# A four-layer stack with a scan: the prologue reordered, dt stored by halves, and new orders of work

**Trace summary.** One profiled execution on the slowest core, in us unless ns is written; L12 is line 12 of the kernel. 1 busy time (PEld: TensorE's weight loads), 2 busy tenths in 40 slices (PEclk: granted clock), 3 DMA queues, 4 the chain that ended last, 5 costly groups with the idle time before them and its releaser, 6 DMA issues.

```text
span 877.4 us, 11888 instructions
## 1 busy us (share of the span) xinstructions
PE 756.0 (86%) x4242; PEld 585.5 (67%) x4242; DVE 630.2 (72%) x1117; ACT 480.9 (55%) x808; POOL 447.0 (51%) x345
## 2 busy tenths in 40 slices
PE   4757576789987899998999999989988998998685
PEld 2433254458756787677767777878768787887574
DVE  3487868898889788888888788978987754462112
ACT  2375645576556767447656657656646443433332
POOL 4288949876748557456765556637254610100100
PEclk9688767979998999999979999999998998999898
DMA  6364725444425434243444423423342000000000
GB/s 205 120 191 144 204 65 163 139 125 121 133 72 156 135 113 114 85 133 97 120 109 133 149 66 110 111 83 96 97 121 60 14 25 1 1 25 1 0 25 25
DMA packets 50863, 85.23 MB, mean 97 GB/s; under 512 B 6274, under 2 KB 13556, under 8 KB 50804
## 3 DMA queue, kind: packets, MB, share of 16 engines
q1 hardware_dynamic: 46580, 80.27, 32.0%
q10 hardware_dynamic: 4224, 4.19, 1.4%
HBM read 76.06 MB, written 8.39 MB: 96 GB/s over the span
## 4 chain that ended last, share of the span: by engine, by line
PE 70%; DVE 12%; ACT 8%; POOL 5%; issue 4%; DMA 1%; SPq 1%; DVEq 0%; POOLq 0%; ACTq 0%
PE gb L1113 13%; PE gb L1165 11%; PE gb L883 8%; PE gb L885 7%; PE gb L884 7%; DVE hst L1378 5%; PE ys L970 4%; PE pb L883 3%; PE gb L997 3%; PE pb L885 2%; PE pb L884 2%; PE gb L1068 2%; PE gb L1093 2%; ACT rows_tm L708 2%; POOL hst L543 2%
## 5 line engine op out<-in xcount | busy, mean ns | idle before, releaser
L543 POOL TENSOR_TENSOR hst<-hst,c_rep 128x1024 f32<-128x1024 f32 x128 | 303.7, 2378 | 16.4 <-DVE hst L1378 8.6
L1378 DVE TENSOR_TENSOR_SCAN hst<-bar,state,ib 128x512 f32<-128x512 f32 x192 | 232.2, 1262 | 2.8 <-ACT bar L699 1.4
L699 ACT ACTIVATE bar<-bar,a_nl 128x512 f32<-128x512 f32 x256 | 170.9, 718 | 29.7 <-DMA bar<-dt_rows 27.9
L561 POOL TENSOR_TENSOR rstd<-veps,mhalf 128x4 f32<-128x4 f32 x24 | 24.3, 1013 | 226.9 <-DVE veps L1401 226.9
L1113 PE MATMUL gb<-vc,pring 128*128 128x257 f32 x544 | 130.8, 384 | 2.8 <-DVE rows_tm L1496 2.8
L1165 PE MATMUL gb<-w_out,mid 128*128 128x256 f32 x512 | 122.2, 383 | 0.0
L1113 PEld LDWEIGHTS gb<-vc,pring 128*128 128x128 f32 x544 | 99.4, 192 | 15.8 <-ACT pring L763 3.0
L1165 PEld LDWEIGHTS gb<-w_out,mid 128*128 128x128 f32 x512 | 94.1, 191 | 17.7 <-issue 6.1
L768 ACT ACTIVATE aring<-gb,absv 128x512 f32<-128x512 f32 x64 | 43.8, 686 | 80.6 <-PE gb L885 80.5
L883 PE MATMUL gb<-xf_h,w_i_h 128*128 128x256 f32 x256 | 77.4, 302 | 7.5 <-DVE mid L1505 7.5
L1505 DVE SCALAR_TENSOR_TENSOR mid<-aring,sgn,gb 128x512 f32<-128x512 f32 x64 | 47.6, 744 | 48.8 <-ACT gb L773 23.4
(11 more groups left out here) (259 smaller groups left out, 1545.4 us busy)
## 6 DMA issues: line engine op xcount, KB each, us to landing
bar<-dt_rows SPq DMA_DIRECT2D x256, 256.0 KB, 3.6
x_pre<-in_x SPq DMA_DIRECT2D x8, 512.0 KB, 4.3
dt_rows<-sp_a SPq DMA_DIRECT2D x8, 512.0 KB, 4.2
out_x<-rows_tm ACTq DMA_DIRECT2D x8, 512.0 KB, 3.0
vc<-in_w_i_t SPq DMA_DIRECT2D x1, 1024.0 KB, 5.0
w_out<-in_w_out_t SPq DMA_DIRECT2D x1, 1024.0 KB, 7.1
vc<-in_lora_b SPq DMA_DIRECT2D x1, 512.0 KB, 5.6
vc<-in_w_cat SPq DMA_DIRECT2D x1, 374.0 KB
```

The source lines that it names most:

```text
L543: pool.tensor_tensor(h, h, c_rep[:, g % 2, :].unsqueeze(1).to_broadcast([P, 2, T]), ALU.mult).then_inc(pr_ok, 1)
L699: nc.scalar.activation(bar[:, k % SLOTS, :], bar[:, k % SLOTS, :], ACT.Exp, scale=a_nl[:, w:w + 1]).then_inc(bar_ok, 1)
L1378: V.tensor_tensor_scan(hst[:, k % RING, e, :], bar[:, (g * TILES + o) % SLOTS, :], ib[:], state[:, o:o + 1] if g % CPB else 0.0, ALU.mult, ...
```

**Starting point.**

- median of 3 runs: 878.21 us (877.66 to 880.21)
- the profiled execution: 879.24 us, span 877.4 us
- TensorE matmul busy: 756.0 us (86%)
- VectorE busy: 630.2 us (72%)
- ScalarE busy: 480.9 us (55%)
- GpSimd busy: 447.0 us (51%)
- chain that ended last: PE 70%, DVE 12%, ACT 8%, POOL 5%

**Task.**

```python
x_in = x @ w_in; proj = x_in @ w_x                 # dt_low, B, C
dt = softplus(dt_low @ w_dt + b_dt) * 0.099 + 0.001
A = -exp(A_log)
# per step:
barA = exp(dt[:, :, None] * A)
inp = einsum('bdn,bn,bd->bn', dt * A, B, u)        # u = x_in
h = barA * h + inp[:, None, :]
y = einsum('bdn,bn->bd', h, C) + Dp * u
...
x = layernorm(x + scan_layer(x))
x = layernorm(x + routed_layer(x))
x = layernorm(x + attention(x))
x = layernorm(x + feed_forward(x))
```

**Patch.** Five things are done, and the code is made general for chunks of other sizes (all eight stay at 512 rows):

- ScalarE splits x ahead of the folded weights.
- TensorE and ScalarE take u ahead of B and C in chunk 0; ScalarE's high part of dt times u then also waits for C's projection, which reads the same buffers.
- GpSimd makes the low part of dt times u ahead of the residual u + x in chunk 0.
- dt goes to DRAM in two halves, each with its own semaphore.
- All position tables are new. In them GpSimd's low parts of w_cat, w_up and w_sh come ahead of the first product, and that of w_i comes in chunk 0 where it came in chunk 1.

A few waits on semaphores move within their engine.

```diff
 POOL_WEIGHTS = (
-    0.5, 9.5, 15.5, 23.5, 23.75,
+    -0.8, -0.6, -0.4, 13.333, 13.667,
 )
 POOL_PRE = (
-    -0.5, 11.333, 11.667, 14.5, 27.5, 28.5, 30.5, 43.25, 43.5, 45.5, 59.667, 60.5, 63.333, 74.4, 75.5, 78.5,
...
+    -0.2, 12.333, 12.667, 14.5, 27.25, 27.75, 31.5, 45.333, 45.667, 47.5, 61.333, 61.667, 63.667, 77.25, 77.75,
...
 # SyncE
-            def keep_dt(g):
-                sp.wait_ge(dt_ok, KD * (g + 1))
-                sp.dma_start(dt_rows[g % 2].rearrange("(k p) t -> p k t", p=P), sp_a[:]).then_inc(dt_kept, 16)
+            def keep_dt(g, j):
+                sp.wait_ge(dt_ok, KD * g + j + 1)
+                sp.dma_start(dt_rows[g % 2, j * P:(j + 1) * P, 0:cols(g)], sp_a[:, j, 0:cols(g)]
+                             ).then_inc(dt_kept[j], 16)
...
-            keep_dt(0)
+            keep_dt(0, 0)
+            keep_dt(0, 1)
             next_x(1)
             for g in range(NCH):
-                sp.wait_ge(dt_kept, 16 * (g + 1))
                 for o in range(TILES):
                     k = g * TILES + o
+                    if o % (TILES // KD) == 0:
+                        sp.wait_ge(dt_kept[o // (TILES // KD)], 16 * (g + 1))
...
 # GpSimd
             pre_x(0)
+            pre_low(0)
             pre_ux(0)
-            pre_low(0)
...
 # ScalarE
             copy(a_h[:], a_rep).then_inc(aw_ah, 1)
...
+            act.wait_ge(consts, 13)
+            pre_x(0)
             act.wait_ge(pw_pre, 1)
             copy(w_pre_h[:], gb[:, 1:3, :]).then_inc(aw_pre, 1)
...
                 act.wait_ge(u_ps, KD * (g + 1))
-                copy(dtu_h[:], dtu(g)).then_inc(dtu_hi, 1)
+                if g == 0:
+                    act.wait_ge(cc_ps, 1)
+                copy(dtu_h[:, :, 0:cols(g)], dtu(g)).then_inc(dtu_hi, 1)
...
-            pre_x(0)
             pre_z(0, 0)
             pre_z(0, 1)
-            pre_b(0)
             pre_u(0, 0)
             pre_u(0, 1)
             pre_dtu(0)
+            pre_b(0)
...
 # TensorE
             pre_z(0, 0)
             pre_z(0, 1)
+            pre_u(0, 0)
+            pre_u(0, 1)
             pre_b(0)
             pre_c(0)
-            pre_u(0, 0)
-            pre_u(0, 1)
             pre_input(0)
...
 # VectorE
                 if g >= 1:
-                    dve.wait_ge(dt_kept, 16 * (g + 1))
+                    dve.wait_ge(dt_kept[j], 16 * (g + 1))
```

More of the change, by code:

```diff
@@ L21 @@
 CPB = S // T
-NCH = B * CPB
+SEQ = S // P
+CHUNKS = (4, 4, 4, 4, 4, 4, 4, 4)
+START = tuple(sum(CHUNKS[:r]) for r in range(len(CHUNKS)))
+SECOND = START.index(SEQ)
+NCH = len(CHUNKS)
 N = 16
@@ L38 @@
 BATCH = 4
-KEPT = CPB + 1
+KEPT = SEQ + TT
 RING = 5
@@ L45 @@
 POOL_WEIGHTS = (
-    0.5, 9.5, 15.5, 23.5, 23.75,
+    -0.8, -0.6, -0.4, 13.333, 13.667,
 )
 POOL_PRE = (
-    -0.5, 11.333, 11.667, 14.5, 27.5, 28.5, 30.5, 43.25, 43.5, 45.5, 59.667, 60.5, 63.333, 74.4, 75.5, 78.5,
-    91.667, 94.5, 95.75, 108.333, 108.667,
+    -0.2, 12.333, 12.667, 14.5, 27.25, 27.75, 31.5, 45.333, 45.667, 47.5, 61.333, 61.667, 63.667, 77.25, 77.75,
+    79.667, 91.75, 92.5, 94.5, 111.333, 111.667,
 )
 POOL_LIFE = (
[L53 to L60, removed]
+    (19.5, 26.5, 27.5, 33.333, 57.25,),
+    (33.667, 41.5, 44.5, 50.5, 63.333,),
+    (51.5, 57.5, 57.75, 69.5, 77.5,),
+    (67.5, 70.5, 79.333, 87.5, 107.75,),
+    (81.5, 91.25, 91.5, 101.5, 115.5,),
+    (97.5, 107.25, 107.5, 113.5, 128.25,),
+    (112.5, 119.5, 126.5, 128.5, 129.25,),
+    (128, 128.75, 129, 129.5, 129.75,),
 )
 ACT_WEIGHTS = (
-    -0.667, 2.25, 2.5, 3.5, 7.5, 12.429, 12.857,
+    -0.6, -0.4, 7.2, 7.4, 7.8, 13.8, 16.333,
 )
 ACT_PRE = (
[4 rows of a table removed]
[4 rows of a table added]
 )
 ACT_LIFE = (
[25 rows of a table removed]
[24 rows of a table added]
 )
 PE_WEIGHTS = (
-    2.2, 2.6, 5.667, 8, 12,
+    2.167, 2.333, 2.833, 12.333, 15.5,
 )
 PE_PRE = (
[4 rows of a table removed]
[4 rows of a table added]
 )
 PE_LIFE = (
[35 rows of a table removed]
[36 rows of a table added]
 )
 DVE_SUMS = (
-    12.667, 18.25, 27.889, 34.5, 43.625, 48.467, 59.333, 66.2, 75.6, 82.8, 91.25, 99.25, 107.4, 114.2, 121.571,
-    130.5,
+    12.4, 18.667, 27.75, 33.333, 40.25, 50.5, 55.714, 66.667, 74.7, 82.5, 89.625, 98.455, 106.333, 111.529, 122.25,
+    129.75,
 )
 DVE_WEIGHTS = (
-    -0.5, 6.25, 6.75, 12.167, 12.333, 13.5,
+    -0.5, 7.5, 12.2, 13.333, 13.667, 17.5,
 )
 DVE_PRE = (
-    2.5, 6.5, 12.5, 12.833, 18.5, 20.4, 27.222, 28.5, 33.5, 37.333, 43.375, 43.75, 48.2, 48.6, 59.556, 59.889,
-    65.857, 67.4, 75.8, 76.333, 83.75, 86.385, 91.375, 91.875, 100.571, 102.333, 107.5, 109.333,
+    2.5, 4.5, 12.6, 12.8, 18.333, 23.5, 27.5, 28.333, 34.25, 37.75, 44.75, 45.4, 50.75, 55.429, 61.167, 61.556,
+    68.667, 72.5, 77.1, 77.45, 84.5, 87.25, 92.25, 92.75, 98.818, 100.667, 109.25, 111.412,
 )
 DVE_LIFE = (
[21 rows of a table removed]
[21 rows of a table added]
 )
@@ L272, in program @@
         q_two = sb("q_two", [P, 2, T], F32R)
-        k_st = sb("k_st", [P, KEPT * T], F32R)
-        vc = sb("vc", [P, KEPT * TT, D + 1])
+        k_st = sb("k_st", [P, KEPT * P], F32R)
+        vc = sb("vc", [P, KEPT, D + 1])
         smax = sb("smax", [P, TT, CPB])
@@ L338, in program @@
         ld_x = sem("ld_x")
-        dt_kept = sem("dt_kept")
+        dt_kept = [sem(f"dt_kept{i}") for i in range(KD)]
         dt_in = [sem(f"dt_in{i}") for i in range(SLOTS)]
@@ L397, in program, with tiles, cols, place @@
         stored = [sem(f"stored{i}") for i in range(3)]
-        n_s = [TT * (g % CPB + 1) for g in range(NCH)]
-        n_p = [[(4 * (g % CPB) + 2 * h + 2) // 2 for h in range(2)] for g in range(NCH)]
-        s_base = [sum(n_s[:g]) for g in range(NCH)]
-        p_base = [[sum(sum(x) for x in n_p[:g]) + (n_p[g][0] if h else 0) for h in range(2)] for g in range(NCH)]
+        def tiles(r):
+            return CHUNKS[r]
+        def cols(r):
+            return CHUNKS[r] * P
+        def place(r):
+            return divmod(START[r], SEQ)
+        def starts(r):
+            return START[r] % SEQ == 0
+        def ends(r):
+            return (START[r] + CHUNKS[r]) % SEQ == 0
+        def key_blocks(r):
+            return place(r)[1] // TT + 1
+        def units(r):
+            return START[r] // 2 * (FB // 2)
+        n_s = [CHUNKS[r] * key_blocks(r) for r in range(NCH)]
+        n_p = [[(place(r)[1] + 2 * h + 2) // 2 for h in range(CHUNKS[r] // 2)] for r in range(NCH)]
+        s_base = [sum(n_s[:r]) for r in range(NCH)]
+        p_base = [[sum(map(sum, n_p[:r])) + sum(n_p[r][:h]) for h in range(len(n_p[r]))] for r in range(NCH)]
+        def score_at(r, i, kk):
+            n = key_blocks(r)
+            return i * n + kk, T if kk < n - 1 else ((START[r] + i) % TT + 1) * P
         def pair(g, n):
@@ L408, in kept @@
         def kept(g, n):
-            return (g - g // CPB) * PAIRS + n + 1
+            return (g - sum(ends(r) for r in range(g))) * PAIRS + n + 1
         def first_channel(o):
@@ L418, in decay_column, with rows_done, main_rows @@
             return first_channel(o) // D8
-        UNITS = 8
         def norm(r, i):
             return (0, 2 * r + i) if i < 2 else (1, r)
-        main_rows = gb[:, 0:2, :].rearrange("p a (t d) -> p (a t) d", d=D)
+        def rows_done(r, i):
+            return 2 * START[r] + (i + 1) * CHUNKS[r] if i < 2 else START[r] + CHUNKS[r]
+        def main_rows(r):
+            return gb[:, 0:2, :].rearrange("p a (t d) -> p (a t) d", d=D)[:, 0:CHUNKS[r], :]
         def main(i):
@@ L436, in pre_bank, with key_tile, key_at @@
         def pre_bank(g, use):
-            return gb[:, PRE0[use], :] if g == 0 and use in PRE0 else pb[:]
+            return (gb[:, PRE0[use], :] if g == 0 and use in PRE0 else pb[:])[:, 0:cols(g)]
         def q_st(r):
             return q_two[:, r % 2, :]
-        def key_tile(r, kt):
-            return (r - r % CPB + kt // TT) % KEPT * TT + kt % TT
+        def key_tile(r, t):
+            return (START[r] + t) % KEPT
+        def key_at(r, kt):
+            return (place(r)[0] * SEQ + kt) % KEPT
         def merge(*streams):
@@ L463, in load_x @@
             def load_x(g):
-                b, c = divmod(g, CPB)
-                sp.dma_start(x_pre[:], a["x"][b, :, c * T:(c + 1) * T].rearrange("(k p) t -> p k t", p=P)
+                b, first = place(g)
+                sp.dma_start(x_pre[:, :, 0:cols(g)],
+                             a["x"][b, :, first * P:first * P + cols(g)].rearrange("(k p) t -> p k t", p=P)
                              ).then_inc(ld_x, 16)
@@ L506, in _ @@
                         if g + 1 < NCH:
-                            keep_dt(g + 1)
+                            keep_dt(g + 1, 0)
+                            keep_dt(g + 1, 1)
                         if g + 2 < NCH:
@@ L537, in product @@
                 pool.wait_ge(scan_ok, 2 * k + 2)
-                h = hst[:, k % RING, :, :]
-                if g % CPB != CPB - 1:
-                    pool.tensor_copy(state[:, 2 * n:2 * n + 2].unsqueeze(2), h[:, :, T - 1:T]).then_inc(st_ok, 1)
+                w = cols(g)
```

(276 more changed lines are left out.)

149 lines of the change are left out of this document (73 added, 76 removed), and 178 rows, old and new, of tables (ACT_LIFE, ACT_PRE, DVE_LIFE, PE_LIFE).

**Forecast.** TensorE was taken to set the pace from 200 us, and before that the first scans and GpSimd. Of some 5 us gained on GpSimd, most was to reach the end: 878.2 - 4.5, predicted 873.5 us, range 863 to 882.

**Effect.** New time over old: 0.9931, so faster.

| | before | after |
|---|---|---|
| median | 878.21 us (19 runs, 872.01 to 884.39) | 871.2 us (19 runs, 866.8 to 881.76) |
| ratio after / before | | 0.9931, 95% interval 0.9911 to 0.9951 |
| the profiled execution's span | 877.4 us | 875.3 us |
| TensorE matmul busy | 756.0 us | 754.1 us |
| mean granted clock of the profiled execution | 0.924 | 0.936 |

The kernel became faster by 0.69%, about 6.1 us (878.21 x 0.0069). One execution differs from the next by several microseconds, so a single span says little; the two profiled spans are only 2.1 us apart. What a trace can be trusted for is the order and length of things inside it.

The account below looks back on a forecast made before the run.

Parts of the forecast that it names:

- The projections start 2.3 us sooner since x is split first: Prologue: the first projection would wait for the weights' low part (18.17) instead of x's (20.44), 2.3 us sooner.
- The residual, now last, ends about where it did, so nothing counts for the first scan: Chunk 0: SyncE's first broadcast still waits for the residual, so none of 4.7 us was counted for the first scan.
- u ahead of B and C gains little: Prologue: little gain, because the high part of dt times u still has to wait for C; no size given.
- GpSimd's stream gains some 5 us: GpSimd, chunks 0 and 1: chunk 0 gains about 1 us, chunk 1 the rest; most reaches the TensorE-bound part.
- The slower way: small waits in the reshuffled orders, 883 us: TensorE, every later chunk: new orders add small waits, some 1 us per chunk beyond the gain, about 883 us; slower 0.20.

**Why the prediction held, and the step that failed.**

The prediction was 873.5 us (863 to 882), faster; measured were 871.2 us and a ratio of 0.9931. Range and direction held, but one step failed, and it holds the main cause.

**The main cause of the measured outcome** is that the scans of chunk 0 start earlier, above all because TensorE's clock no longer falls to half for the projections of the prologue. Counted from the end of the folded weights' low part, the first scan came after 26.1 us before and 22.1 after. The projections took 14.4 us in the profile before and 9.9 in the one after. In the two profiles whose TensorE waited 4.38 us for x's low part (the kernel before, and the old prologue with the new orders), the clock was at half as the projections began; in the four with the new prologue it waited 2.07 us, and in the two with a fill not at all, and the clock stayed full. How long it stays at half varies: with the old prologue and the new orders the projections took 11.2 us, not 14.4, so the 4.5 us between 14.4 and 9.9 is what one execution lost and not a fixed price. The kernel before with nothing but six idle-filling matmuls added had its projections at full clock and its first scan after 22.5 us, and took 2.5 us less (ratio 0.9971, 0.9944 to 0.9997); the new prologue and halved store with all old orders took 3.8 us less (0.9957, 0.9924 to 0.9990), its first GpSimd product being 3.8 us earlier at the same load time. That the start reaches the end was shown by the opposite: ScalarE slowed in the changed kernel so that the first product came 4.4 us later gave back 4.7 us, uncertain by about 3. The Trainium skill, "TensorE: Matmul & The Clock Gate", Part 1, has the clock set between these two rates by how busy TensorE has been; these traces agree.

- *The projections start 2.3 us sooner since x is split first.* Right in size: the idle ahead of them fell from 4.38 to 2.07 us. What those 2.3 us do to the clock was missed, and in the profiles that is worth another 4.5 us (14.4 to 9.9).
- *The residual, now last, ends about where it did, so nothing counts for the first scan.* This step failed. It took the length of the projections, 14.4 us, over from the trace of before, where most of it had run at half clock. Counted from the end of the weights' low part, the first broadcast was issued after 16.3 us where it had been issued after 20.4, and the first scan came after 22.1 where it had come after 26.1. The order of the waits was right: SyncE still issues the first broadcast only after the residual (36.42 us, the residual ending at 35.97).
- *u ahead of B and C gains little.* For the first scan alone no trace contradicts this, but with the new orders the position of u seems to matter; no run moves u alone, so this is read from traces. With u early, VectorE begins its constants for the last layer at 28.69 us, ahead of GpSimd's low parts (from 31.31). The last four are still held up beside these, but the input term is ready at 38.3 + 0.7 = 39.0 us, before the first scan needs it. With the old prologue, the new orders and the clock held by the fill, VectorE took the input term's product at 44.80 though TensorE had it at 40.42, and TensorE waited 4.51 us for the last of the constants; that put off chunk 1's first projection, and with it the scans behind it. With the old prologue the new orders lost: 1.0062 without the fill, 1.0030 with it. The Trainium skill, "SBUF — State Buffer", section "SBUF: two separate sides", says that VectorE, for an instruction in a two-port mode or with two SBUF inputs, shares a pair of SBUF ports with GpSimd, and that whichever of the two starts first holds the pair for its whole instruction while the other blocks. The trace fits: a VectorE instruction of 0.23 us lasted 2.38 us beside GpSimd's 2.37.
- *GpSimd's stream gains some 5 us.* The mechanisms are in the trace: w_cat's low part (1.76 us) moved into idle time, the idle ahead of chunk 1's residual fell by 1.9 us (2.5 predicted), and w_i's low part of 4.55 us (4.7) stands in chunk 0. The next x's low part no longer holds GpSimd: the first product came 2.7 us after the first scan where it came after 4.2 (1.3 us predicted). But this is most likely the smaller part of the gain. The kernel with the new prologue and the old orders, which has none of the moved low parts, already gained 3.8 us; the new orders add some 2.3 us (0.9957 to 0.9931), and the two intervals overlap. The sum came out near the measured one with most of it booked under the wrong term, which is luck.
- *The slower way: small waits in the reshuffled orders, 883 us.* It didn't happen to the change, but the new orders alone on the old prologue measured 883.8 us. The new orders gain only on the new prologue: which is why the parts (3.8 gained, 5.4 lost) don't add up to 6.1.

Open: what the halved store is worth (the change with dt stored whole had a ratio of 0.9971, 0.9942 to 1.0001, against 0.9931), by which later wait it could act, and which of the new positions help after chunk 1. The kernels with the new tables also show a higher mean granted clock (medians 0.930 to 0.941) than those with the old (0.923 to 0.928), and no run separates that from the positions themselves.

**What to carry to other kernels.**

A stretch of matmuls priced from a trace carries the clock of that trace: look at the granted clock before taking its length over, and at how long TensorE idles ahead of it, since a change that shortens the idle can change the rate of the matmuls that follow. Where the idle can't be removed, matmuls without a purpose in it can pay: here six of them took 2.5 us off the kernel. Orders tuned for one start can lose on another, so the two are tried together and apart.

**What the runs showed of the hardware.**

- After 4.38 us of idle the projections began at half clock and took 14.4 us in one profile and 11.2 in another; after 2.07 us of idle they ran at full clock and took 9.9 us in each of four. With six extra matmuls in the idle they started 0.6 us later than in the kernel before, and the whole still took 2.5 us less.
- Among the executions of one kernel, the faster ones tend to have the higher mean granted clock: the changed kernel ran 866.8 us at a mean of 0.945 and 877.08 us at 0.936. With the new tables the mean was higher (median 0.94, against 0.923 for the kernel before) even where the time was not lower: the new orders on the old prologue had 0.93.
- The prologue's loads vary between executions: the weights' low part ended between 17.23 and 20.09 us in these profiles, so early events are compared from there.
